# Returning expert results to their tokens: a scatter per tile and plain loads in place of gathers

**Profiler page.** The page is one execution under the profiler, slowest core; times in us unless marked ns, Lnnn a source line. Parts: engine busy times, 40 slices in busy tenths (PEclk is TensorE's granted clock), DMA queues, the critical chain, the costliest instruction groups (busy, mean ns, idle before and its releaser), DMA issues.

```text
span 456.3 us, 7297 instructions
## 1 busy us (share of the span) xinstructions
PE 401.9 (88%) x1989; PEld 309.2 (68%) x1989; DVE 362.4 (79%) x593; ACT 225.0 (49%) x616; POOL 234.5 (51%) x221
## 2 busy tenths in 40 slices
PE   6898999996999999996999999999989999999300
PEld 6787988895667677674777677767667777767200
DVE  3879955964699999998799999999995355479961
ACT  3745443244364454642376864665447744564200
POOL 3621157746577877774000000006877777777871
PEclk9997999999899999998899999999999999999855
DMA  7998422254455766585734333335657996665662
GB/s 177 348 411 325 172 99 98 75 183 138 134 182 167 224 205 199 188 242 156 205 105 120 93 98 108 108 97 162 193 165 206 268 241 191 176 190 166 197 173 77
DMA packets 55878, 80.55 MB, mean 177 GB/s; under 512 B 8480, under 2 KB 47264, under 8 KB 55584
## 3 DMA queue, kind: packets, MB, share of 16 engines
q1 hardware_dynamic: 44064, 52.02, 37.0%
q0 software_dynamic: 9216, 25.96, 18.8%
q10 hardware_dynamic: 2560, 2.10, 1.7%
HBM read 43.48 MB, written 36.57 MB: 175 GB/s over the span
## 4 chain that ended last, share of the span: by engine, by line
PE 35%; DMA 19%; DVE 19%; issue 13%; POOL 7%; SPq 3%; ACT 2%; DVEq 1%; POOLq 0%; ACTq 0%
DMA xs_dram<-xrow,slot_i 14%; PE gate L983 14%; PE ps_y L1006 10%; POOL xs_dram L588 6%; DVE qkv L1086 3%; DVE prod L1086 3%; PE ps_y L999 3%; PE up L973 3%; DVE inter_s L1524 2%; PE misc L1033 2%; DVE sc L1086 2%; DVE yacc L1606 2%; SPq L428 1%; DVE yacc L1590 1%; SPq L466 1%
## 5 line engine op out<-in xcount | busy, mean ns | idle before, releaser
L983 PE MATMUL gate<-wrec,xgT 128*128 x444 | 154.5, 471 | 3.1 <-ACT xgT L717 2.1
L588 POOL DMA_INDIRECT xs_dram<-xrow,slot_i x96 | 109.7, 1143 | 53.9 <-DMA xs_dram<-xrow,slot_i 24.1
L608 POOL DMA_INDIRECT gat<-y_dram,slot_i x50 | 56.8, 1135 | 113.9 <-DMA y_dram<-y_s 99.3
L1006 PE MATMUL ps_y<-wrec,interT 88*128 x444 | 115.1, 382 | 0.0
L983 PEld LDWEIGHTS gate<-wrec,xgT 128*128 128x128 f32 x444 | 77.4, 194 | 29.6 <-issue 6.5
L1006 PEld LDWEIGHTS ps_y<-wrec,interT 88*128 88x128 f32 x444 | 76.0, 191 | 6.6 <-issue 0.3
L1524 DVE SCALAR_TENSOR_TENSOR inter_s<-gate,xg,gate_s 128x176 f32<-128x176 f32 x111 | 43.6, 392 | 44.5 <-ACT gate_s L725 44.0
L725 ACT ACTIVATE gate_s<-gate 128x176 f32<-128x176 f32 x111 | 35.2, 317 | 73.6 <-PE ps_y L999 68.6
L745 ACT ACTIVATE y_s<-ps_y 128x256 f32<-128x256 f32 x107 | 41.0, 383 | 57.0 <-PE up L973 54.4
L999 PEld LDWEIGHTS ps_y<-ident,inter_s 128*88 128x88 f32 x222 | 26.8, 123 | 37.7 <-issue 19.6
L973 PE MATMUL up<-ident,xg 128*128 128x128 f32 x222 | 43.9, 280 | 8.6 <-DMA xg<-xs_dram 8.6
(11 more groups left out here) (215 smaller groups left out, 622.0 us busy)
## 6 DMA issues: line engine op xcount, KB each, us to landing
xg<-xs_dram SPq DMA_DIRECT2D x111, 136.0 KB, 2.5
y_dram<-y_s SPq DMA_DIRECT2D x111, 128.0 KB, 2.0
wrec<-wexp SPq DMA_DIRECT2D x14, 608.0 KB, 14.8
xs_dram<-zrow SPq DMA_DIRECT2D x1, 2176.0 KB, 12.3
xs_dram<-zrow SPq DMA_DIRECT2D x16, 136.0 KB, 1.8
xn_dram<-xrow SPq DMA_DIRECT2D x8, 256.0 KB, 3.4
qkv<-xn_dram SPq DMA_DIRECT2D x8, 256.0 KB, 4.7
xs_dram<-xrow,slot_i POOLq DMA_INDIRECT x96, 2.7
```

Of the source, the lines that this page charges most:

```text
L588: nc.gpsimd.indirect_dma_start(xs_dram[0:DONE[max(d for d in DONE if d <= c)] * P, :], bass.IndirectOffsetOnAxis(slot_i[:, o:o + 1], 0), x ...
L608: nc.gpsimd.indirect_dma_start(places[place_of(n)][:, there:there + H], None, y_dram[0:DONE[max(d for d in DONE if d <= first)] * P, :], b ...
L983: last = nc.tensor.matmul(guA[t % 2][:, 0:2 * I], xgT[:, t % 2, k * P:(k + 1) * P], wrec[:, bass.ds(record + k * 2 * I, 2 * I)], start=(k ...
L1006: last = nc.tensor.matmul(ps_y[:, t % 2 * 2 * H:t % 2 * 2 * H + H], interT[:, t % 2, k * P:(k + 1) * P], wrec[0:HALF, bass.ds(record + KT ...
```

**Starting point.**

| | us |
|---|---|
| median of 3 runs (452.98 to 455.41) | 454.99 |
| profiled execution, its own time | 458.16 |
| its span | 456.3 |
| TensorE busy | 401.9 (88%) |
| VectorE busy | 362.4 (79%) |
| GpSimd busy | 234.5 (51%) |
| ScalarE busy | 225.0 (49%) |
| x scatters on GpSimd, 96 | 109.7 |
| result gathers on GpSimd, 96 | from 310.2 to 446.8 us |

**Task.**

```python
T, E, TOP_K = 2048, 16, 6
topk_idx, topk_weight = gate(hs)                       # 6 experts of each token
comb = zeros((T, E)).at[arange(T)[:, None], topk_idx].add(topk_weight)
for e in range(E):
    inter = silu(hs @ gate_proj[e].T) * (hs @ up_proj[e].T)       # 256 -> 176
    out = out + comb[:, e:e + 1] * (inter @ down_proj[e].T)       # 176 -> 256
x = x + attention(xn) + out + shared(xn)
```

**Change tried.** The tiles carry, beside the weights, a number for each expert: the row `6 * token + place` of a new table `y_home` (padding rows carry 1e6, which the scatter skips). For each tile, ScalarE copies the column of its expert out of the loaded tile to an integer table (`home_rows`, a tile ahead). SyncE stores the tile's result to `y_dram` as before, loads it back to a ring of six buffers, and GpSimd scatters it to `y_home`, paced at three scatters per two tiles from tile 38 on; the last four tiles are scattered from `y_s` directly. SyncE loads each of the 42 pieces from `y_home` with one plain transfer into one of five places (seven before). VectorE adds 30 of the 42 in the loop, from tile 87 on. Rows of `xs_dram` grow from 272 to 288 numbers, and the pace of the x scatters is counted from scatter 36 (40 before).

```diff
-XW = H + NE
+XW = H + 2 * NE
+NOWHERE = 1e6
-PACED = 40
+PACED = 36
 YRING = 4
+HOME_FROM = 38
+YBACK = 6
+DIRECT = NT - YRING
-FEW, PLACES = 4, 7
+PLACES = 5
 ADD_AT = {}
-for _n in range(24):
-    ADD_AT.setdefault(76 + 14 * _n // 9, []).append(_n)
+for _n in range(30):
+    ADD_AT.setdefault(87 + _n if _n < 18 else 105 + (_n - 18) // 2 if _n < 24 else 109 + (_n - 24) // 3, []).append(_n)
+def home_at(s):
+    return HOME_FROM + 2 * s // 3
+def back_at(s):
+    return max(home_at(s), s + 4)
+def read_at(n):
+    return next((t for t, some in ADD_AT.items() if n in some), NT + 3)
...
+            def load_back(s):
+                sp.wait_ge(put[s % YRING], 16 * (s // YRING + 1))
+                if s >= YBACK:
+                    sp.wait_ge(home[(s - YBACK) % LANES], 16 * ((s - YBACK) // LANES + 1))
+                sp.dma_start(y_back[:, s % YBACK, :], y_dram[s * P:(s + 1) * P, :]).then_inc(back[s % YBACK], 16)
+            by_token = y_home.rearrange("(c p k) w -> p c k w", p=P, k=TOP)
+            def load_results(n):
+                first, last, k = FETCHES[n]
+                landed(sp, home, DONE[max(d for d in DONE if d <= first)])
+                if n >= PLACES:
+                    sp.wait_ge(added, n - PLACES + 1)
+                else:
+                    sp.wait_ge(att_ok, 2 * B)
+                sp.dma_start(places[n % PLACES][:, 0:(last - first) * H].rearrange("p (c w) -> p c w", w=H), by_token[:, first:last, k, :]
+                             ).then_inc(got[n % PLACES], 16)
...
-            for t in range(NT + 3):
+            sent_back = read = 0
+            for t in range(NT + 4):
                 if t + LEAD < NT:
                     load_tile(t + LEAD)
-                if t >= 3:
+                if 3 <= t < DIRECT + 3:
                     store_tile(t - 3)
+                while sent_back < DIRECT and back_at(sent_back) <= t:
+                    load_back(sent_back)
+                    sent_back += 1
+                while read < len(FETCHES) and read_at(read) <= t:
+                    load_results(read)
+                    read += 1
...
-            for n, (first, last, k) in enumerate(FETCHES):
-                if k == 0 and first in DONE:
-                    stored(first)
-                if before_at(n) is not None:
-                    pool.wait_ge(added, before_at(n) + 1)
-                elif n >= FEW:
-                    pool.wait_ge(att_ok, 2 * B)
-                for c in range(first, last):
-                    o, there = c * KEEP + k, (c - first) * H
-                    nc.gpsimd.indirect_dma_start(places[place_of(n)][:, there:there + H], None,
-                                                 y_dram[0:DONE[max(d for d in DONE if d <= first)] * P, :],
-                                                 bass.IndirectOffsetOnAxis(slot_i[:, o:o + 1], 0)).then_inc(got[place_of(n)], 16)
+            for s in range(NT):
+                pool.wait_ge(mid_ok, min(home_at(s), NT))
+                if s >= LANES:
+                    pool.wait_ge(home[s % LANES], 16 * (s // LANES))
+                if s < DIRECT:
+                    pool.wait_ge(back[s % YBACK], 16 * (s // YBACK + 1))
+                    rows = y_back[:, s % YBACK, :]
+                else:
+                    pool.wait_ge(y_sb, s + 1)
+                    rows = y_s[:, s % YRING, :]
+                nc.gpsimd.indirect_dma_start(y_home[:, :], bass.IndirectOffsetOnAxis(home_i[:, s:s + 1], 0), rows, None,
+                                             bounds_check=T * TOP - 1, oob_is_err=False).then_inc(home[s % LANES], 16)
...
+            def home_rows(t):
+                if t % 4 == 0:
+                    group = id_sets[t // 4 % 2]
+                    nc.scalar.load(group, e_row[0:1, t:t + 4])
+                    for i in range(4):
+                        id_at[t + i] = nc.scalar.snap(group[i], min_val=H, max_val=H + NE - 1)
+                nc.scalar.activation(home_i[:, t:t + 1], xg[:, t % RING, bass.ds(id_at[t] + NE, 1)], ACT.Copy)
+            act.wait_ge(xg_in[0], 16)
+            home_rows(0)
             for t in range(NT + 3):
                 if t < NT:
                     gate(t)
+                if t + 1 < NT:
+                    home_rows(t + 1)
...
                 do(nc.vector.tensor_tensor(comb, chosen.rearrange("p (c e) -> p c e", e=NE), ce(SC), ALU.mult))
-                settle()
+                do(nc.vector.tensor_tensor_scan(area(VAL, 256), seg[:, :], chosen, 0.0, ALU.mult, ALU.add))
+                settle(1)
                 do(nc.vector.tensor_reduce(total, comb, AX.X, ALU.add))
-                settle()
+                settle(1)
+                do(nc.vector.tensor_tensor(xw[:, :, H + NE:XW], ce(VAL), first_f[:, :].unsqueeze(2).to_broadcast([P, TOK, NE]), ALU.add))
+                settle(1)
```

More of the change, by code:

```diff
@@ L212, in build @@
         xs_dram = nc.dram_tensor("xs_dram", [(NT + 1) * P, XW], F32).ap()
-        y_dram = nc.dram_tensor("y_dram", [NT * P, H], F32).ap()
+        y_dram = nc.dram_tensor("y_dram", [DIRECT * P, H], F32).ap()
+        y_home = nc.dram_tensor("y_home", [T * TOP, H], F32).ap()
         yacc = at("yacc", [P, TOK * H])
@@ L223, in build @@
         mask8 = at("mask8", [P, WIN])
[L224 to L230, removed]
         slot_i = at("slot_i", [P, KEEP * TOK], I32)
@@ L251, in build @@
         zrow = at("zrow", [P, XW])
+        lane_f = at("lane_f", [P, 1])
+        stats = at("stats", [P, TOK, 6])
+        mv = at("mv", [P, TOK, 2])
+        rstd = at("rstd", [P, TOK])
+        expo = at("expo", [P, 8])
+        idle = at("idle", [P, 1])
+        first_f = at("first_f", [P, TOK])
         assert cursor[0] <= after_q, cursor[0] - after_q
@@ L271, in build @@
         mx = at("mx", [P, 2, P])
+        home_i = at("home_i", [P, RT], I32)
         assert cursor[0] <= t_at + 2 * T * 4
@@ L277, in build @@
         interT = at("interT", [HALF, 2, 2 * P])
-        gat = at("gat", [P, FEW - 1, WIDE * H])
+        y_back = at("y_back", [P, YBACK, H])
+        gat = at("gat", [P, WIDE * H])
         assert cursor[0] <= after_t, cursor[0] - after_t
@@ L289, in build @@
         lt = at("lt", [2 * NE, LTS, 2 * P], F32, sil_at)
+        gw = at("gw", [P, KT, 2 * NE], F32R)
         both = at("both", [2 * NE, NE])
@@ L313, in build @@
         got = [sem(f"got{i}") for i in range(PLACES)]
+        back = [sem(f"back{i}") for i in range(YBACK)]
+        home = [sem(f"home{i}") for i in range(LANES)]
         added = sem("added")
@@ L364, in by_lane @@
             return table[ROWS * b:ROWS * (b + 1), :].rearrange("(c r) w -> r c w", c=C)[r]
-        places = [gat[:, i, :] for i in range(FEW - 1)] + [spare[:, :], sc[:, 0:WIDE * H]] + [prod[:, i, H:H + WIDE * H] for i in range(2)]
+        places = [gat[:, :], spare[:, :], sc[:, 0:WIDE * H]] + [prod[:, i, H:H + WIDE * H] for i in range(2)]
         def bank(n):
@@ L450, in _ @@
                 sp.dma_start(raw[:, m, :], wall[m]).then_inc(raw_in[m], 16)
-            sp.wait_ge(zeros, 1)
+            sp.wait_ge(zeros, 2)
             zero_tiles(sp, FULL, NT + 1, tail_zeros)
@@ L512, in _ @@
             for i in range(YRING):
-                sp.wait_ge(put[i], 16 * len(range(i, NT, YRING)))
+                sp.wait_ge(put[i], 16 * len(range(i, DIRECT, YRING)))
         @block.gpsimd
@@ L519, in _ @@
             nc.gpsimd.memset(expo[:, :], -0.5).then_inc(gen, 1)
-            nc.gpsimd.memset(zrow[:, :], 0.0).then_inc(zeros, 1)
+            nc.gpsimd.memset(zrow[:, 0:H + NE], 0.0).then_inc(zeros, 1)
+            nc.gpsimd.memset(zrow[:, H + NE:XW], NOWHERE).then_inc(zeros, 1)
             pool.wait_ge(gen, 3)
@@ L562, in _ @@
                                     pattern=[[1, P]], channel_multiplier=-1).then_inc(tables, 1)
+            nc.gpsimd.iota(first_f[:, :], [[P * TOP, TOK]], base=-1, channel_multiplier=TOP,
+                           allow_small_or_imprecise_dtypes=True).then_inc(tables, 1)
             nc.gpsimd.memset(seg[:, :].rearrange("p (c e) -> p c e", e=NE)[:, :, 0:1], 0.0).then_inc(tables, 1)
@@ L590, in _ @@
                                              ).then_inc(sent[n % LANES], 16)
-            def stored(c):
-                for i in range(YRING):
-                    pool.wait_ge(put[i], 16 * len(range(i, DONE[c], YRING)))
-            for n, (first, last, k) in enumerate(FETCHES):
-                if k == 0 and first in DONE:
-                    stored(first)
-                if before_at(n) is not None:
-                    pool.wait_ge(added, before_at(n) + 1)
-                elif n >= FEW:
-                    pool.wait_ge(att_ok, 2 * B)
-                for c in range(first, last):
-                    o, there = c * KEEP + k, (c - first) * H
-                    nc.gpsimd.indirect_dma_start(places[place_of(n)][:, there:there + H], None,
-                                                 y_dram[0:DONE[max(d for d in DONE if d <= first)] * P, :],
```

(19 more changed lines are left out.)

**Effect.** Change in run time: +7.8%.

The changed kernel takes 491.55 us (median of 10 runs, 487.9 to 496.78), the kernel before 456.05 us beside it: a ratio of 1.078, 95% interval 1.0716 to 1.0843, some 35 us slower. Medians take in every run; ratios and intervals leave out those executions that fell into a second, slower state, and are taken against the kernel before beside them.

A forecast was written before the change was run, and what follows sets the result against it. The last results were taken to bound the end, with VectorE's additions waiting on gathers. Removing 8.0 us of idle time from 455.0 and leaving 3.5 us of waits gave 450.5 us, range 443 to 460.

The forecast's parts named there:

- The step that failed: Tiles 100 to 110: nine more wide additions of 0.95 us, or narrower ones, on VectorE; last tile some 5 us later.
- 455.0 - 8.0 + 3.5 us: Whole kernel: 8 us of VectorE idle time at the end removed, 3.5 us left as waits, giving 450.5 us.
- The rival it named: From tile 87: in-order loads make VectorE wait, 0.5 us in each of 24 tiles, about 462 us; chance of slower 0.26.
- a tile's load in the kernel before (2.5 us): Behind the last scatter: plain loads of results, priced by a tile's load at 2.5 us.
- the end behind the last tile gets shorter: Behind the last tile: six gathers per token block go, leaving one scatter, plain loads and six additions of 0.42 us.
- had 8 and left 3.5: End of kernel: at best VectorE's whole 8 us idle goes; 3.5 us stays as waits on last scatter and loads.
- The 3.98 us that it read as a wait: End of kernel before: VectorE's additions said to wait 3.98 us on a gathered block.
- Scatters on GpSimd and the copies on ScalarE: Loop: GpSimd issues one scatter a tile from tile 38; ScalarE's copy, some 0.2 us a tile, hides in idle half.
- The store of the output: After 450 us: the output store takes 6 us and stays.

**Why the prediction was wrong.**

A piece is one of the 42 transfers that bring results back from `y_home` for an addition; the stretch is the time from the gate product of tile 87 to that of tile 110, each from one profiled execution.

- The main cause: in the stretch VectorE waits at its additions for pieces that are issued in the same tile, on SyncE's in-order queue behind a tile's store and load back, and it holds up the next gate product, on which a later store of that queue depends in turn. The stretch took 109.6 us instead of 71.8. With the pieces loaded and added behind the loop it took 72.5 us, although all scatters and loads back were still there. With the pieces issued up to three tiles earlier, same bytes and same additions, it took 92.8 us, and the kernel 474.14 us or 1.033 of the kernel before, where the change took 1.078.
- The second part of that loss is the pieces' bytes. With a third of the bytes (two thirds of the results left out of the sum, the additions as wide as before) the stretch fell from 109.6 to 95.4 us with late issue and from 92.8 to 83.7 us with early issue. So late issue is worth 12 to 17 us and the bytes 9 to 14, and either makes the other worse. The transfers crowd each other: with pieces issued early, a tile's load of 144 KB took 11.0 us to land between 360 and 390 us, at a DMA share of 1.08, and 5.2 us with a third of the pieces' bytes, at 0.99.
- What is left: with early issue and a third of the bytes the stretch took 83.7 us, against 72.5 without pieces. Some 5 of these 11 us lie between tiles 105 and 110, where VectorE's own work leaves little room: the stretch holds 27 additions where the kernel before had 14, nine of them in these five steps, and VectorE was busy there for 16.24 of 17.34 us, where the steps took 12.24 us before. The other 6 us stay open: the bytes that are left, and SyncE standing still until scatters have landed, were not separated. Loading the tiles six ahead instead of four, beside early issue of all bytes, took the stretch from 92.8 to 90.8 us, and two executions of one code had 92.8 and 94.9.
- The step that failed: the prediction priced the additions that move into the loop as VectorE's work alone. It let the last tile come some 5 us later, because VectorE would have nine more additions of 0.95 us and only 3 us to spare, and its sum, 455.0 - 8.0 + 3.5 us, has no term for a wait in the loop. The last gate product came 33.3 us later (455.3 against 422.0). Between 353 and 455 us VectorE was busy 53.27 of 102 us and waited 45.5 us for pieces. The 5 us of work were about right: in the five steps from tile 105 to 110 VectorE had 16.5 us of work, and before they took 12.2 us in all. The waits were put at nothing.
- The rival it named was the right mechanism at the wrong size: pieces issued in the tile that adds them, in order, so that VectorE waits and holds back the next product, priced at 0.5 us in each of 24 tiles and 462 us. The stretch lost 1.6 us a tile over 23 tiles (37.8 us), unevenly: 6.1 us in the first step, 7.8 in the next 11, 23.8 in the last 11. The loads were priced as a tile's load in the kernel before (2.5 us); a piece has 384 KB instead of 136 and took 4.6 us (the first eight 5.2 to 7.9), and store, load back and issue stand in front of it in the same queue.
- What was right: the end behind the last tile gets shorter. From the last gate product to the last addition it took 18.7 us instead of 28.0. VectorE's idle time there fell from 8.1 to 2.8 us, where the prediction had 8 and left 3.5; the other 4.0 of the 9.3 us are additions that moved into the loop (15 are left behind the last product, 20 before). The 3.98 us that it read as a wait was a gather's way to its landing: VectorE waited there nine times, for at most 1.1 us. Scatters on GpSimd and the copies on ScalarE cost the loop nothing that shows: without the pieces the loop ran at the pace of before. The time from the last product to the last addition, before and after (window and its us; busy us and count of TensorE, its weight loads, VectorE, ScalarE, GpSimd; clock, DMA share, GB/s):

```profile
422.01:450.01 28.00, 3.75 (x18) 2.38 (x16) 19.88 (x27) 2.42 (x7) 20.60 (x18) 0.63 0.63 179
455.31:473.99 18.68, 4.07 (x10) 2.79 (x10) 15.86 (x23) 1.15 (x3) 6.57 (x5) 0.50 0.49 132
```

- The store of the output did not stay at 6 us. It took 12.2 us from the last addition to the end, because SyncE issues its 20 output stores, 0.6 us each, only behind its last load. With early pieces, putting the stores of the first three of the output's five parts between the last loads cut this part from 12.9 to 4.5 us and the kernel from 1.0334 to 1.0174 of the kernel before (474.14 to 470.56 us). The Trainium skill, in "DMA: Bandwidth & Descriptors", section "Issuing engines are not separate DMA queues", says that the sequencer's time to start a transfer is usually small beside the transfer itself. In this tail it is not small: one such store landed after a median of 2.1 us, and 20 issues in a row set the end.

With pieces issued early and output stores between the last loads the kernel took 470.56 us, still 1.7% above the one before: the shorter tail does not pay for what the pieces cost in the loop.

**What to carry to other kernels.**

When work moves from one engine's queue to another that runs in order, write down what stands in front of it there, and whether the next entry of that queue depends on whoever waits for this one. If it does, the latency is paid again and again in the loop (here once in three tiles) and a busy share says nothing; the load must be issued more tiles ahead than its landing takes, under the traffic that the change itself brings. A plain load is not priced by a smaller one under less traffic (here 4.6 us against 2.5), and a queue that gets new work late in the kernel also delays the stores that used to run there freely.

**What the runs showed of the hardware.**

- TensorE's clock made the stalls late in the loop dearer. The granted clock was 1.00 from tile 87 to 99, 0.88 from 99 to 105 and 0.79 from 105 to 110, where the kernel before had 1.00 in all three. The view in order of time of TensorE in the kernel after, around a wait of 4.25 us:

```profile
407.70 1.45 PE L1040 MATMUL gate<-wrec,xgT 128*128 x4 [1.24 <-DVE inter_s L1584]
413.40 0.63 PE L1056 MATMUL ps_y<-ident,inter_s 128*88 128x128 f32 x2 [4.25 <-ACT y_s L787]
...
415.95 2.38 PE L1040 MATMUL gate<-wrec,xgT 128*128 x4
...
421.06 1.45 PE L1040 MATMUL gate<-wrec,xgT 128*128 x4 [1.43 <-DVE inter_s L1584]
```

  The four products of a tile take 1.45 us before it and 2.38 us behind it, and 1.45 us again five microseconds later; the granted clock between 410 and 425 us is 0.77, a mixture of 1.2 and 2.4 GHz. This agrees with the Trainium skill, "TensorE: Matmul & The Clock Gate", Part 1: the clock is throttled by default and activity releases it.

- The landing of the same tile load of 144 KB grew with the traffic: 3.0 us (median of the kernel after), 8.1 us between 360 and 390 us of that kernel (290 GB/s), and 11.0 us there with pieces issued early, where pieces, loads back, scatters and the attention's loads overlapped (303 GB/s, nearly all packets under 2 KB).
